# When VectorE makes the low part of G of the first group in a conditioned transformer block

### What is the reference?

```python
def film(x, cond, w, b):
    scale, shift = jnp.split(cond @ w + b, 2, axis=-1)
    return x * (1.0 + scale[:, None, :]) + shift[:, None, :]

h = film(rmsnorm(x, norm1_w), cond, film1_w, film1_b)
Q, K, V = h @ q_w + q_b, h @ k_w + k_b, h @ v_w + v_b
attn = softmax(einsum('bnd,bmd->bnm', Q, K) * D ** -0.5)
x = x + (einsum('bnm,bmd->bnd', attn, V) @ proj_w + proj_b)
h = film(rmsnorm(x, norm2_w), cond, film2_w, film2_b)
out = x + (gelu(h @ mlp_w1 + mlp_b1) @ mlp_w2 + mlp_b2)
```

### Which lines change?

In VectorE's program `low_G(0)` moves ahead of the last two of the four film products of batch 1, of the coefficients of batch 1 and of the squares of group 2. Nothing else is changed; VectorE does the same instructions in another order.

```diff
-            film_products(0, 1, late_place)
+            film_products(0, 1, late_place, range(2))
+            low_G(0)
+            film_products(0, 1, late_place, range(2, 2 * DT))
             coefficients(0, 1)
             squares(2)
-            low_G(0)
             for g in range(1, GROUPS):
                 low_columns(g, slice(g * GW, (g + 1) * GW))
                 low_V(g - 1)
```

### What did one profiled run look like?

One profiled execution on the slowest core, in us unless ns is written; L12 is line 12 of the kernel. 1 busy time (PEld: TensorE's weight loads), 2 busy tenths in 40 slices (PEclk: granted clock), 3 DMA queues, 4 the chain that ended last, 5 costly groups with the idle time before them and its releaser, 6 DMA issues.

```text
span 227.5 us, 3463 instructions
## 1 busy us (share of the span) xinstructions
PE 215.7 (95%) x1260; PEld 188.1 (83%) x1260; DVE 151.6 (67%) x292; ACT 111.1 (49%) x207; POOL 72.3 (32%) x102
## 2 busy tenths in 40 slices
PE   0898999999999999999999999999999999999994
PEld 0677888897799999999999999888788878889993
DVE  0499875589799998899988973148624852445222
ACT  3157655334633355433368860494449444644440
POOL 1565763001366314752445316046004500200000
PEclk9999999999999999999999999999999999999999
DMA  5994001046866777763566462000610061002002
GB/s 166 339 411 194 3 0 46 0 156 198 274 207 215 250 231 251 232 201 119 173 221 209 133 192 79 3 0 0 225 54 0 6 218 53 3 0 92 0 3 92
DMA packets 18161, 29.86 MB, mean 131 GB/s; under 512 B 2144, under 2 KB 12128, under 8 KB 18016
## 3 DMA queue, kind: packets, MB, share of 16 engines
q1 hardware_dynamic: 15696, 21.25, 29.3%
q10 hardware_dynamic: 2448, 8.39, 9.8%
HBM read 17.58 MB, written 12.06 MB: 130 GB/s over the span
## 4 chain that ended last, share of the span: by engine, by line
PE 78%; DVE 12%; DMA 3%; ACT 2%; issue 2%; SPq 1%; ACTq 1%; DVEq 0%
PE psum L785 34%; PE psum L859 19%; PE psum L914 9%; PE psum L906 5%; PE psum L912 5%; DMA raw<-in_film_wT_dram 3%; PE psum L803 3%; ACT probs L425 2%; PE psum L797 2%; DVE row_max L652 2%; PE psum L777 1%; DVE x_rows L750 1%; SPq L195 1%; DVE raw L672 1%; DVE probsT L677 1%
## 5 line engine op out<-in xcount | busy, mean ns | idle before, releaser
L731 DVE TENSOR_TENSOR G_all<-probs,G_all 128x512 fp32r<-128x512 f32 x32 | 22.6, 717 | 44.4 <-ACT G_all L501 44.4
L859 PEld LDWEIGHTS psum<-V_all,probsT 128*128 128x128 f32 x384 | 47.4, 188 | 2.1 <-DVE probsT L677 0.8
L785 PE MATMUL psum<-hT,w 128*128 128x512 f32 x192 | 49.1, 392 | 0.0
L859 PE MATMUL psum<-V_all,probsT 128*128 128x256 f32 x384 | 48.0, 281 | 0.4 <-DVE probsT L677 0.4
L785 PE MATMUL psum<-hT,G_all 128*128 128x512 f32 x192 | 46.7, 393 | 0.0
L501 ACT ACTIVATE probs<-psum,vcol 128x512 f32<-128x512 f32 x32 | 22.0, 689 | 44.7 <-PE psum L785 44.3
L785 PEld LDWEIGHTS psum<-hT,G_all 128*128 128x128 f32 x192 | 35.0, 188 | 7.3 <-ACT probs L425 0.3
L785 PEld LDWEIGHTS psum<-hT,w 128*128 128x128 f32 x192 | 35.5, 188 | 6.8
L436 ACT CAST probsT<-keys_first 128x1024 fp32r<-128x1024 f32 x16 | 16.8, 1049 | 32.1 <-DVE raw L672 15.5
L341 POOL TENSOR_TENSOR x_rows<-x_rows,add_row 128x256 f32<-128x256 f32 x16 | 11.9, 742 | 63.8 <-DVE probsT L677 63.8
L914 PE MATMUL psum<-w,G_all 128*128 128x512 f32 x84 | 30.5, 398 | 0.0
(11 more groups left out here) (74 smaller groups left out, 256.7 us busy)
## 6 DMA issues: line engine op xcount, KB each, us to landing
keys_first<-crossing SPq DMA_DIRECT2D x64, 128.0 KB, 3.0
crossing<-raw ACTq DMA_DIRECT2D x8, 512.0 KB, 3.7
crossing<-turned ACTq DMA_DIRECT2D x7, 512.0 KB, 3.9
out_dram<-x_rows SPq DMA_DIRECT2D x7, 256.0 KB, 3.1
x_rows<-in_x_dram SPq DMA_DIRECT2D x3, 512.0 KB, 9.0
rows_crossing<-raw SPq DMA_DIRECT2D x3, 512.0 KB, 2.6
raw<-rows_crossing SPq DMA_DIRECT2D x12, 128.0 KB, 2.9
raw<-in_film_wT_dram SPq DMA_DIRECT2D x2, 512.0 KB, 8.6
```

The lines of the kernel that those rows point to most:

```text
L731: dve.tensor_tensor(gelu[:, m, LO, :], gelu_full[:, m % 2, :], gelu[:, m, HI, :].bitcast(F32), ALU.subtract).then_inc(gelu_ready, 1)
L785: last = pe.matmul(dst, stationary(a, k), moving(b, k), start=(n == len(tiles) * len(PASSES) - 1), stop=(n == 0))
L859: last = pe.matmul(bank(6 + t % 2, D), probsT[:, t % 2, a, k, :], V_all[:, t // KT * KT + k, s, :], start=(n == 0), stop=(n == KT * len(PA ...
```

### What were the times without the change?

| | |
|---|---|
| measured time | 229.34 us, median of 3 runs (229.23 to 229.49) |
| span of the profiled execution, first to last instruction | 227.5 us |
| TensorE matmul busy | 215.7 us (95%) |
| VectorE busy | 151.6 us (67%) |
| ScalarE busy | 111.1 us (49%) |
| GpSimd busy | 72.3 us (32%) |
| chain that ended last, by engine | TensorE 78%, VectorE 12%, DMA 3% |
| granted TensorE clock | 1.000 over the span |

### What did the forecast say?

VectorE and TensorE were taken to set the pace in turns where the change acts; the removed wait gains about 0 and the transposes come 0.65 us later: 229.34 + 0.65 = 229.99 us, predicted 230.0 us, range 229.5 to 230.5 us.

### What happened to the run time?

The kernel now needs 0.62% more time.

The changed kernel takes 230.80 us (median of 5 runs, 230.40 to 231.05) against 229.23 us before (5 runs, 228.98 to 229.49): ratio 1.0062, 95% interval 1.0049 to 1.0074. It is slower by about 1.4 us by the ratio; the two medians differ by 1.57 us.

A forecast was written before the change was run, and what follows sets the result against it.

The forecast's parts named there:

- the early low part would gain nothing: TensorE's projection: its 0.38 us wait for the low part goes, but the low columns still end near 23.8 us; gain about 0.
- the squares would pass their delay through GpSimd to the transposes: Group 2: squares end near 22.6 us instead of 21.25, GpSimd's mean begins 0.84 us later, TensorE's transposes 0.65 us later.
- nothing behind would give it back: From the transposes to the end: waits nearly all TensorE's, one of 0.4 us, so no slack against the 0.65 us.
- The step that failed: GpSimd, group 2: mean begins near 22.65 us instead of 21.81, so normed rows end near 26.35 us instead of 25.51.
- The way out that I named: VectorE: slow square takes 0.42 us instead of 0.87, work ends 0.45 us sooner, transposes only 0.2 us late: 229.55 us.

### Why was the prediction right in direction and wrong in size?

**The main cause of the slowdown** is that the squares of group 2, which fed GpSimd's inverse root mean square just in time, came behind the low part of G. GpSimd then starts its mean 1.18 us later, and starts it while VectorE runs the low columns of group 1, beside which its two small instructions take 0.62 us more. TensorE waits 1.28 us for the normed rows where it waited for none, its transposes begin 1.71 us later, and everything behind them moves along. Moving the squares alone behind the low part, with nothing else changed, made the kernel before take 230.31 us against 229.25 us; leaving the low part early and taking only the squares forward brought the changed kernel from 230.80 to 229.80 us, more than half of the way back.

**What was right.** I forecast that the early low part would gain nothing, since TensorE would wait for the low columns of group 1 instead: the wait of 0.38 us for the low part went and one of 0.85 us for the low columns came. I forecast that the squares would pass their delay through GpSimd to the transposes, and that nothing behind would give it back: from the transposes to the end it is 201.9 us, before 201.7.

**What was wrong: the size of that delay.** I had 0.65 us at the transposes and 230.0 us in all; it was 1.71 us and 230.8 us, above the 230.5 us at which my range ended. My own terms give 0.70 us and not 0.65: transposes near 26.5 us, before 25.80 us. That slip is small beside the rest. The step that failed took the delay of the squares, 0.84 us at GpSimd, and carried it on with GpSimd's durations of the kernel before. Two terms were too small:

- GpSimd's mean began 1.18 us later (4.74 us instead of 3.56 behind the first film product of batch 1 on VectorE, from which both traces are counted), not 0.84. The squares ended 1.58 us later, where I had let them end where the low part had ended, 1.35 us later, as if VectorE's work kept its length in a new order. It did not: beside GpSimd's high columns two instructions were stretched, a film product to 0.82 us and a sum of the coefficients to 0.45 us (0.42 and 0.17 us before), in place of one square of 0.87 us. And the mean began 0.16 us behind the squares, where I had reckoned with about 0.05.
- GpSimd's two small instructions took 0.51 and 1.32 us instead of 0.20 and 1.01 us. These 0.62 us were not in my sum at all. They belong to the place, not to the delay: with the squares put between the two halves of the low part, the same instructions, begun beside the second half, took 0.20 and 1.01 us, and the kernel 229.34 us, against 229.25 us before. The price stood in the trace of the kernel before, one group earlier, where the same two instructions began beside the low columns of group 0:

```profile
13.98 1.69 DVE L573 TENSOR_TENSOR hT<-h_full,hT 128x512 fp32r<-128x512 f32 x2
...
14.61 0.51 POOL L283 TENSOR_SCALAR meansq<-sumsq 128x4 f32<-128x4 f32 x1
...
15.20 1.34 POOL L286 TENSOR_TENSOR rstd<-meansq,power 128x4 f32<-128x4 f32 x1
```

The later start and the longer small instructions give 1.18 + 0.62 = 1.80 us, and 0.05 us more in the normed rows; 0.14 us of it was taken up, because the transposes had followed the rows by 0.29 us before, behind the projection, and now follow them by 0.15: 1.71 us.

**The way out that I named** was that VectorE's work would end sooner, because the slow square would lose its neighbour. The square did (0.42 us), but the film product and the coefficients took its place beside the high columns, and the low columns ended later: 5.79 us behind the first film product, before 5.53. With the squares taken forward behind the early low part, this kind of delay was what was left of the loss: two stretched instructions, low columns that ended at 5.91 us, transposes 0.38 us later than before.

**Which pairs slow each other** can be read off the operands and the order of starting. The stretched instructions meet where VectorE reads two operands from SBUF (squares, film products, the sum of the coefficients, low columns) while GpSimd reads SBUF too. The low part of G of the first group, with one operand in PSUM, took 1.40 or 1.41 us wherever it ran whole, and GpSimd's mean, begun beside it, took 0.20 us. That it is the place of the operand and not the kind of operation shows in the trace of before: GpSimd's first normed row, begun beside the low columns (a subtraction of two SBUF operands), took 0.85 us; the next one, begun beside the low part of V (a subtraction with one operand in PSUM), took 0.48 us. And it is the start that counts, not the overlap: with the low part split, GpSimd's power began at 22.35 us, 0.15 us ahead of the low columns, ran mostly beside them and took 1.01 us.

The Trainium skill, in "SBUF — State Buffer", section "Who interferes with whom", says that a VectorE instruction with two SBUF inputs contends with a GpSimd instruction that reads SBUF, and that one with at most one SBUF input, outside the two-port modes, does not. By that rule the low part of G is the good neighbour, and these traces agree (0.20 against 0.51 us for the mean). The section also says that the order of issue, and not the shape of the operation, decides which of the two has to wait. The traces agree here too: the low columns of group 1, already running, took 1.28 or 1.29 us in all five kernels, while the GpSimd instructions that began beside them paid.

What stays open: the first film product stands between 17.53 and 18.95 us in the five profiled executions, in the order of VectorE's wait for the film weights at the beginning (0.9 to 2.3 us). Single runs scatter too, in the kernel with the squares taken forward from 229.03 to 231.43 us. So the split of the 1.4 us by the ratio into the two terms rests on the traces rather than on the times.

### What carries over to other kernels?

Before moving work ahead on an in-order engine, list what it passes, and follow each of these to its reader on the other engines: here the passed squares had only about 0.4 us to spare (they ended 0.56 us ahead of GpSimd's mean, which needs 0.16 us behind them), and the moved low part led to a wait that was only one of two ending together. When a delay is carried through another engine, look up what will run beside it at the new time, and whether the trace already has the same pair somewhere: here an instruction of VectorE with two SBUF operands slowed the GpSimd instruction that began beside it (0.51 us for the mean), and one with an operand in PSUM did not (0.20 us). So put the instruction with the PSUM operand where GpSimd's urgent work begins, if the dependencies leave the order open.

### What did the runs show of the hardware that was not expected?

An instruction of GpSimd on only four elements per partition is slowed too: the mean of squares went from 0.20 to 0.51 us beside VectorE's low columns, and the power behind it from 1.01 to 1.32 us, in the changed kernel, and to 0.51 and 1.33 us with the squares alone moved behind the low part. A sum of four elements on VectorE went from 0.17 to 0.45 us beside GpSimd's high columns; it ended at 21.24 us, as these did (19.63 + 1.60 = 21.23 us).

What a GpSimd instruction loses in this kernel depends on how much of VectorE's instruction is left when it begins. GpSimd's mean ended 0.05 to 0.07 us behind the one instruction of VectorE beside which it began: at 22.78 us behind a low column that ended at 22.72 us in the changed kernel, at 22.42 behind 22.35 with the squares alone moved, and, with the squares taken forward, at 22.97 behind a film product that ended at 22.92, so that it took only 0.25 us there. In the same way the first normed row took 0.85 us with 0.50 us of a low column left, 0.59 us with 0.25 us left, and the rows begun beside the low part of V took 0.47 or 0.48 us.
